# The delta-rule stage of an audio tower: loops written out, the inversion moved whole into the next stage

**Profiler page.** One profiled execution on the slowest core, in us unless ns is written; L12 is line 12 of the kernel. 1 busy time (PEld: TensorE's weight loads), 2 busy tenths in 40 slices (PEclk: granted clock), 3 DMA queues, 4 the chain that ended last, 5 costly groups with the idle time before them and its releaser, 6 DMA issues. The chain is left out here.

```text
span 3150.8 us, 46471 instructions
## 1 busy us (share of the span) xinstructions
PE 2437.6 (77%) x16426; PEld 1421.0 (45%) x16426; DVE 2086.6 (66%) x4507; ACT 1207.4 (38%) x1948; POOL 649.8 (21%) x632
## 2 busy tenths in 40 slices
PE   6657777777669999858887877687687878776598
PEld 2232222222234444336665656543465655665343
DVE  2348888898747777667777777513777777773332
ACT  4555444454332222423333333244333333331332
POOL 0004555555500000032222221102222222220000
PEclk9878888888869999968877788778788888886699
DMA  1000000000000000012112222100212222220000
GB/s 33 7 2 1 1 1 1 0 0 1 27 14 0 0 0 0 25 31 40 31 36 39 42 42 42 31 14 7 38 32 38 42 42 42 42 39 13 15 0 27
DMA packets 280800, 65.88 MB, mean 21 GB/s; under 512 B 272968, under 2 KB 274464, under 8 KB 280224
## 3 DMA queue, kind: packets, MB, share of 16 engines
q1 hardware_dynamic: 280608, 63.09, 10.3%
HBM read 44.20 MB, written 18.86 MB: 20 GB/s over the span
## 5 line engine op out<-in xcount | busy, mean ns | idle before, releaser
L1659 PE MATMUL fw_p<-fw_w,fw_xs 128*127 128x512 f32 (+1 forms) x512 | 303.3, 716 | 124.0 <-issue 50.3
L907 POOL TENSOR_TENSOR ma_hc<-ma_state,ma_c 128x508 f32<-128x508 f32 x256 | 302.3, 1184 | 361.5 <-DVE ma_state L994 273.2
L2075 DVE TENSOR_TENSOR fw_lane_p<-fw_lane_a,fw_lane_x 128x126 f32<-128x126 f32 (+22 forms) x992 | 286.5, 289 | 126.0 <-DMA fw_lane_a<-fw_a_dram 98.4
L994 DVE TENSOR_TENSOR_SCAN ma_state<-ma_da,ma_ps_dbx 128x510 f32<-128x510 f32 x256 | 311.4, 1216 | 32.6 <-issue 24.1
L2079 DVE TENSOR_TENSOR fw_lane_x<-fw_lane_x,fw_lane_p 128x126 f32<-128x126 f32 (+22 forms) x992 | 288.9, 291 | 34.0
L809 PE MATMUL ma_ps_y<-ma_hc,const 128*128 128x508 f32 x480 | 256.5, 661 | 8.3 <-POOL ma_hc L907 8.3
L1659 PEld LDWEIGHTS fw_p<-fw_w,fw_xs 128*127 128x127 f32 x512 | 109.0, 257 | 192.2 <-issue 134.8
L989 DVE TENSOR_TENSOR ma_ps_dbx<-ma_ps_b,ma_dtx 128x508 f32<-128x508 f32 x256 | 172.6, 674 | 32.1 <-PE ma_ps_b L793 28.3
L1094 ACT ACTIVATE ex_sig<-ex_gate,ex_gate_scaled 128x508 f32<-128x508 f32 x128 | 87.6, 684 | 264.6 <-PE ex_gate L1064 264.6
L886 ACT ACTIVATE ma_da<-ma_dt,ma_a 128x508 f32<-128x508 f32 x256 | 168.6, 708 | 39.2 <-DVE ma_dt L946 39.1
L793 PE MATMUL ma_ps_b<-ma_bc,select 128*128 128x508 bf16 x128 | 55.7, 435 | 150.9 <-DVE ma_ps_dbx L989 147.7
(11 more groups left out here) (304 smaller groups left out, 4896.3 us busy)
## 6 DMA issues: line engine op xcount, KB each, us to landing
fw_lane_a<-fw_a_dram SPq DMA_DIRECT2D x64, 256.0 KB, 4.4
fw_a_dram<-fw_a_t SPq DMA_DIRECT2D x128, 64.0 KB, 2.1
fw_x_dram<-fw_lane_x SPq DMA_DIRECT2D x64, 128.0 KB, 2.9
fw_x_rows<-fw_x_dram SPq DMA_DIRECT2D x128, 64.0 KB, 2.4
fw_x_t<-fw_x_dram SPq DMA_DIRECT2D x128, 64.0 KB, 2.4
x_in<-in_x SPq DMA_DIRECT2D x4, 512.0 KB
ex_gate_up<-in_gate_up SPq DMA_DIRECT2D x1, 2048.0 KB
out<-h SPq DMA_DIRECT2D x1, 2032.0 KB, 7.0
```

The lines of the kernel that those rows point to most:

```text
L907: pool.tensor_tensor(two(hc[m % 8][:, :]), state[m % 4][:, :, 1:L + 1], two(c_kept[n % 2][:, :]), ALU.mult).then_inc(s["hc"], 1)
L994: dve.tensor_tensor_scan(line(state[m % 4][:, :, :]), line(da[h][n % 4][:, :, :]), line(dbx[h]), 0.0, ALU.mult, ALU.add).then_inc(s["scan" ...
L1659: pe.matmul(bank[0:C, bk, u * NH:u * NH + n] if name == "beta" else bank[0:C, bk, 0:n], xs[:, u * C:(u + 1) * C], w[:, at:at + n], start=T ...
L2075: dve.tensor_tensor(p, lane_a[:, j:j + 1, j + 1:BLOCK].to_broadcast(shape), lane_x[:, 0:shape[1], j:j + 1].to_broadcast(shape), ALU.mult)\
```

**Timings so far.**

| | us |
|---|---|
| median of three runs | 3153.73 |
| the profiled execution | 3152.57 |
| its span, first to last instruction | 3150.8 |
| TensorE busy in the span | 2437.6 (77%) |
| VectorE busy | 2086.6 (66%) |
| ScalarE busy | 1207.4 (38%) |
| GpSimd busy | 649.8 (21%) |
| mean granted TensorE clock | 0.843 |

**Reference program.**

```python
def step(W, inp):                       # per position, 8 heads of 64
    qt, kt, vt, bt = inp
    wk = jnp.einsum('bhde,bhe->bhd', W, kt)
    v_new = bt * (vt - wk)
    W = W + jnp.einsum('bhd,bhe->bhde', v_new, kt)
    out = jnp.einsum('bhde,bhe->bhd', W, qt)
    return (W, out)

q = jax.nn.softmax(q, axis=-1)          # k likewise; beta = sigmoid(beta)
attn = delta_rule(q, k, v, beta)
o = jnp.einsum('sbd,od->sbo', attn.reshape(slen, bsz, H * D), out_w)
return x + o
```

**Modification.** Every `Fori` becomes a Python `range`, so each pass is written out with its counts as constants, on all engines and in all phases. In `fast_weights` three things move besides. On VectorE the 31 steps stand in the stage after the batch's own, behind the q shifts; the transposition of the blocks stands behind the k shifts of the stage after that one's end. On GpSimd the copy into `xs` and the masks stand ahead of the reset. On TensorE and ScalarE the order of the blocks in a stage is written anew: all projections of k, beta and q together ahead of `below_blocks`, turns and `sum_a` between the links of the chain, the v projections in the middle, the first chunk's scores ahead of the output projection. `right_hand_side` gets a wait for `second_sum`, as its tile is now still read by the chain when its turn comes.

```diff
-            with eng.Fori(0, (B - 2) // 2) as step:
+            for step in range((B - 2) // 2):
                 first = step * 2
...
-                x_left = b * 32
-                work_out(pool, x_left)
-                pool.wait_ge(cleared, 1)
-                pool.wait_ge(s["x_out"], x_left)
-                pool.tensor_copy(lane_x[:, :, :].rearrange("p c i -> p (c i)"), unit).then_inc(s["unit"], 1)
                 pool.wait_ge(s["proj_v"], c + 2)
                 pool.tensor_copy(xs[:, :], k.xn[:, cols((b + 1) % B, L)]).then_inc(s["copied"], 1)
                 for u in chunks:
                     pool.wait_ge(s["qk_copied"], c + u + 1)
...
+                x_left = b * 32
+                work_out(pool, x_left)
+                pool.wait_ge(cleared, 1)
+                pool.wait_ge(s["x_out"], x_left)
+                pool.tensor_copy(lane_x[:, :, :].rearrange("p c i -> p (c i)"), unit).then_inc(s["unit"], 1)
...
                 project("beta", 1, BETA, "q_t", c)
+                project("q", 0, PROJ_Q[0], "qk_even", c)
+                project("q", 1, PROJ_Q[1], "qk_copied", c)
                 below_blocks()
-                project("q", 0, PROJ_Q[0], "qk_even", c)
-                corner_blocks()
-                project("q", 1, PROJ_Q[1], "qk_copied", c)
-                solve_first(0)
                 turn("kb", 0, kb[0], TURN_KB[0], "kb", "beta_exp", b + 1)
                 turn("k", 0, k_rows[0], TURN_K[0], "rows_k", "shift_k", c + 1)
-                join_rest(0)
+                corner_blocks()
                 turn("kb", 1, kb[1], TURN_KB[1], "kb", "shift_q", c + 1)
                 turn("k", 1, k_rows[1], TURN_K[1], "rows_k", "shift_k", c + 2)
+                solve_first(0)
+                sum_a(0)
+                join_rest(0)
                 solve_second(0)
+                project("v", 0, PROJ_V[0], "a_t", c + 1)
                 next_state()
                 first_outputs(0, NH)
                 carry()
-                sum_a(0)
+                project("v", 1, PROJ_V[1], "a_t", c + 1)
                 solve_first(1)
                 sum_a(1)
                 join_rest(1)
-                project("v", 0, PROJ_V[0], "a_t", c + 1)
+                turn("q", 0, q_rows[0], TURN_Q[0], "rows_q", "shift_q", c + 2)
+                turn("q", 1, q_rows[1], TURN_Q[1], "rows_q", "a_t", c + 2)
                 solve_second(1)
                 second_outputs()
...
                     if prepares:
                         dve.wait_ge(s["proj_v"], c + u + 1)
+                        if substitutes:
+                            dve.wait_ge(s["second_sum"], upto[u])
...
                 shift("k", 1)
-                go_on(SPLIT, SPLIT + 1)
+                turn_blocks()
                 if prepares:
...
                 shift("q", 1)
-                go_on(SPLIT + 1, SPLIT + 3)
+                go_on(0, 6)
+                sums("q", 0)
+                inverse_sums("q", 0)
+                go_on(6, 8)
                 rest(0)
-                sums("q", 0)
+                go_on(8, 12)
                 sums("q", 1)
...
-                go_on(SPLIT + 8, SPLIT + 13)
+                go_on(14, 20)
                 rest(1)
-                go_on(SPLIT + 13, SPLIT + 17)
+                go_on(20, BLOCK - 1)
                 right_hand_side(0)
-                go_on(SPLIT + 17, BLOCK - 1)
                 right_hand_side(1)
+                mask_qk(0)
                 if substitutes:
                     r_at = k.r[:, cols(b - 2, L)]
...
-                mask_qk(0)
                 mask_qk(1)
-                begin(0, SPLIT)
-                turn_blocks()
```

More of the change, by code:

```diff
@@ L168, in _ @@
             pe.wait_ge(pad_zero, 2 * WIDE)
-            with pe.Fori(0, NT // WIDE) as step:
+            for step in range(NT // WIDE):
                 i = step * WIDE
@@ L201, in _ @@
             act.wait_ge(loaded, 16 * 6)
-            with act.Fori(0, NT // WIDE) as step:
+            for step in range(NT // WIDE):
                 i = step * WIDE
@@ L227, in _ @@
             dve.wait_ge(x_loaded, 16 * 4)
-            with dve.Fori(0, NT // WIDE) as step:
+            for step in range(NT // WIDE):
                 i = step * WIDE
@@ L565, in _ @@
         def _(pool):
-            with pool.Fori(0, NT // WIDE) as step:
+            for step in range(NT // WIDE):
                 i = step * WIDE
@@ L717, in run @@
                 tile(u, u, u == 1, True)
-            with eng.Fori(0, NT // 2 - 2) as step:
+            for step in range(NT // 2 - 2):
                 for u in range(2):
@@ L1047, in _ @@
             pe.wait_ge(loaded, 64)
-            with pe.Fori(0, NT) as t:
+            for t in range(NT):
                 done = t * NHF
@@ L1087, in _ @@
             act.wait_ge(ready, 2)
-            with act.Fori(0, NT) as t:
+            for t in range(NT):
                 done = t * NHF
@@ L1103, in _ @@
             dve.wait_ge(ready, 2)
-            with dve.Fori(0, NT) as t:
+            for t in range(NT):
                 done = t * NHF
@@ L1867, in stage @@
                 join_rest(1)
-                project("v", 0, PROJ_V[0], "a_t", c + 1)
+                turn("q", 0, q_rows[0], TURN_Q[0], "rows_q", "shift_q", c + 2)
+                turn("q", 1, q_rows[1], TURN_Q[1], "rows_q", "a_t", c + 2)
                 solve_second(1)
                 second_outputs()
-                turn("q", 0, q_rows[0], TURN_Q[0], "rows_q", "shift_q", c + 2)
-                turn("q", 1, q_rows[1], TURN_Q[1], "rows_q", "a_t", c + 2)
-                project("v", 1, PROJ_V[1], "a_t", c + 1)
-                project_out()
                 sum_qk(0, 0)
                 sum_qk(0, 1)
+                project_out()
                 sum_qk(1, 0)
@@ L1953, in stage @@
                     ins.then_inc(s["below"], 1)
-                exp("k", 1, k_rows[1])
-                corner(0, "corner_upper")
-                corner(2, "corner_lower")
                 exp("q", 0, q_rows[0])
-                solved(0, 0)
-                exp("q", 1, q_rows[1])
                 turned("kb", 0, TURN_KB[0], kb_t[par][0])
                 turned("k", 0, TURN_K[0], k_t[0])
+                corner(0, "corner_upper")
+                turned("k", 1, TURN_K[1], k_t[1])
+                corner(2, "corner_lower")
+                exp("q", 1, q_rows[1])
+                solved(0, 0)
+                copy_a(0)
                 solved(0, 1)
-                turned("k", 1, TURN_K[1], k_t[1])
                 if substitutes:
@@ L2046, in turn_blocks @@
                 def turn_blocks():
[L2047 to L2049 removed]
+                    if substitutes:
+                        x_rows_ready, below_before = b * (16 * NB) - 16 * NB, b - 2
+                        work_out(dve, x_rows_ready, below_before)
                         dve.wait_ge(s["x_rows"], x_rows_ready)
[L2051 to L2052 removed]
+                        dve.wait_ge(s["below_sum"], below_before)
                         dve.transpose(x_turned[:, :, :].rearrange("p n i -> p (n i)"),
```

18 lines of the change are left out of this document (4 added, 14 removed).

**Effect.** Change in run time: -2.5%.

The changed kernel takes 3075.7 us (median of 4 runs, 3072.8 to 3080.6) against 3154.2 before: ratio 0.9753, 95% interval 0.9736 to 0.9770. That is 78 us gained where 120 were forecast: the direction held, the size was two thirds. The time lies in the whole range (2985 to 3100) but 11 us outside the forecast's own (3005 to 3065), and nearer to the half-clock rival (3097) than to the forecast (3034).

The account below looks back on a forecast made before the run. VectorE's work with hand-overs, 34.7 us a delta stage, was taken as the bound; with waits 38.3, 4.0 less. 3152.57 - 112 (stages) - 6 (head, tail) - 2 (other loops) = 3033, against the median 3034 us; range 2985 to 3100, its own 3005 to 3065.

Parts of the forecast that it names:

- half-clock rival: TensorE stays at half clock for the first half of a delta stage: 40.5 us a stage, 3097 us; chance 0.22.
- What bounds the stage, and the waits that go: Delta stage: VectorE's work with hand-overs, 34.7 us, bounds it; waits for A (3.1 us) and q maximum (1.05) go.
- The way of X: X's write to DRAM and read-back: back 8.1 us after the inversion in the mean; VectorE waits 1.2 us a stage.
- The first leg: Delta stage, from the inversion's end to the transposition: 7.1 us of VectorE work, then 1.2 us waiting for X.
- from the transposition to the first remainder: Delta stage: VectorE's work 10.7 us, the substitution chain 10 at full clock; VectorE waits 0.5 us for the remainders.
- Collisions: VectorE steps slowed beside GpSimd's work in a delta stage: change taken as 0 us, bounds -1.5 and +1.5.
- The jump: The delta loop's jump on TensorE: costs 1.0 us in every second stage beyond the `xs` copy, and goes.
- Head, tail and the rest: Delta layers' first and last stages gain 6 us together (tail 0); loops written out elsewhere gain 2 us.
- The fetch rival: Written-out code must be fetched and stops engines in the delta stages: 44.3 us a stage, 3201 us; chance 0.08.
- the floor: Rival: in the delta stages all VectorE waits hide except the projection's: 36.4 us a stage, 2980 us; chance 0.12.

**Why the prediction came out as it did.**

- *What bounds the stage, and the waits that go.* Right in kind: the wait for A and that for the q maximum are gone, those for the remainders fell from 29.1 to 13.4 us, the k projection stands behind the last mask, and the hand-overs stayed (2.5 us, 2.4 before).
- *The way of X.* The first leg was forecast as 7.1 us of work and 1.2 of waiting, 8.3, and measured 8.3. Its waits were shared out otherwise: for the projection 1.7 a stage (1.3 forecast; 1.28 at full clock and 2.2 at half), for X 0.4 in thirteen stages (1.2), for the masks 0.4 (0.6). That the leg agrees to a tenth is partly luck: one wait was taken too long, another too short. The forecast gave A's request ten microseconds to land and did not ask what it does to X on the way: 1.0 us at `x_rows`' landing and 12 us of the program.
- *The failed step: from the transposition to the first remainder.* Forecast: 10.7 us of VectorE's work, 10 for the chain at full clock, with waits 11.2. Measured 12.8. Both estimates in it were short. VectorE's own work is 11.9 us, as the six stages show in which it waits for nothing: one more collision than counted falls into it, 0.92 and 1.08 us where 0.2 were due each, which is 0.9 of the 1.2 us. The chain was taken at full clock, and in 22 of the 28 stages 6.8 us or more of it run at half: VectorE then waits 0.8 to 2.1 us, 0.9 in the mean of all, where 0.5 was taken. TensorE's order also has the turns of k between the below and the corner blocks now (1.0 us waiting for GpSimd in the stage shown).
- *Collisions, taken as 0.* They cost 0.9 us a stage: by line, the steps' busy time is 147.4 + 119.8 = 267.2 us in fourteen stages against 128.2 + 126.0 = 254.2 before, inside the bounds of 1.5. The masks did not leave the steps, as the forecast had it: one now meets the last step of each inversion (1643.91, beside GpSimd's 1643.69). Of the steps over 0.5 us in both layers 60 run beside the q scaling and 30 beside the masks, before and after; beside the k scaling there were 4 and are now 30. The Trainium skill ("SBUF — State Buffer", section "SBUF: two separate sides") says that a VectorE operation with two SBUF inputs and a GpSimd operation that reads SBUF exclude each other. The trace agrees: the step at 1625.11 takes 1.08 us beside the q scaling and its neighbours 0.2 to 0.3, while operations from PSUM keep their 0.69. Taking away 1.4 us of them gave back 0.4 of the stage, so the sum over VectorE alone was the wrong form: the waits are not added to its work, they fill the legs.
- *The half-clock rival.* It had 40.5 us a stage, the forecast 38.3; 39.4 lies midway, and so does the clock: stretches of 3.4 to 6.8 us at 0.50 (one of 10.2) instead of up to 17. The forecast of over 0.9 in the layers was not met: where it names 0.79 and 0.81, the whole layers (1351.1 to 2041.2 and 2148.7 to 2836.5) now read 0.85 and 0.86. The 0.89 and 0.91 above are of the fourteen stages alone, which had 0.83 in both layers.
- *The jump.* Priced at 1.0 us in every second stage, 14 us, inside the count of the stages. It is not a number of its own: 7 us in the old order, 32 in the new.
- *Head, tail and the rest.* Forecast 8 us gained; the profiled runs give 4 lost (77.0 in all, 40.4 + 40.6 in the stages). The tail, taken as 0, lost 4: the last interval between transpositions is 39.1 us in the first layer and 37.7 in the second, 36.0 and 36.8 before. The scan, which was to stay within 6 us, read 8 more; in the time the loops elsewhere are worth nothing that can be told.
- *The fetch rival and the floor.* No sign of the first, on VectorE or TensorE; the floor's 36.4 us a stage needed further edits.

**What to carry to other kernels.**

Where two engines and a transfer hand a stage round between them, add up the legs from one hand-over to the next, each with its own latest engine, and not one engine's work plus its waits; then move the work that has no deadline (here the inversion's steps and the output projection) into the legs that wait. A transfer that has time itself may still slow one that has none: look at what is in flight beside the one on the path. Price a jump or a wait only in the order in which it will stand.

**What was not expected of the hardware.**

A's two reads of 256 KB in flight beside X's four of 64 KB made these land in 3.2 instead of 2.2 us. TensorE's jump cost 3.6 us where its passes waited for nothing else. Pauses of 0.9 and 1.6 us were followed by half clock in some stages and not in others; filling them with ten matmuls moved the half clock to the blocks behind and gained nothing.
